# Layer 0 of a graph network: one product of the virtual columns for two chunks, and one zeroing on another queue

### What does this kernel compute?

```python
h = x
for i in range(weight.shape[0]):          # 5 layers
    m = h @ weight[i]
    msgs = m[src] * edge_attr[:, None]
    agg = jax.ops.segment_sum(msgs, dst, num_segments=n_nodes)
    h = gru_cell(agg, h, w_ih, w_hh, b_ih, b_hh)
```

### What does the change do?

Layer 0 no longer multiplies the virtual columns after every chunk. Entries named `merge` in `FIRST_LAYER` do it after chunks 1, 3, 5 and 6, and each then adds to the chunks it names; a chunk's accumulators stay open till then. The gates of chunk 0 come after chunk 3 in place of chunk 2. The load of the virtual columns is issued after the first three groups of the ring in place of after the fifth. The zeroing of the first chunk's columns (5600 KB) moves from SyncE's queue to ScalarE's, right behind that of the virtual columns and ahead of the store of the edge weights, and without a wait for the zeroing before it.

```diff
--- before.py
+++ after.py
@@ -61,8 +61,10 @@
 ZS, ZG = SG, VS // SG - 1
 ZERO_COLS = ((VB, COLS),) + tuple((c * CH, (c + 1) * CH) for c in range(NCH))
 EARLY = (NCH - 1) * CH // P
-FIRST_LAYER = (("agg", 0), ("agg", 1), ("agg", 2), ("gates", 0), ("agg", 3), ("gates", 1), ("rows", 0), ("agg", 4), ("gates", 2), ("rows", 1),
-               ("agg", 5), ("gates", 3), ("rows", 2), ("gates", 4), ("rows", 3), ("agg", 6), ("gates", 5), ("rows", 4), ("gates", 6), ("rows", 5))
+FIRST_LAYER = (("agg", 0), ("agg", 1), ("merge", (0, 1)), ("agg", 2), ("agg", 3), ("merge", (2, 3)), ("gates", 0), ("gates", 1), ("rows", 0),
+               ("agg", 4), ("gates", 2), ("rows", 1), ("agg", 5), ("merge", (4, 5)), ("gates", 3), ("rows", 2), ("gates", 4), ("rows", 3),
+               ("agg", 6), ("merge", (6,)), ("gates", 5), ("rows", 4), ("gates", 6), ("rows", 5))
+MERGES = [at for what, at in FIRST_LAYER if what == "merge"]
 assert VB + 2 * VS <= PAD_DST < COLS and KG * KGS == NT and NP >= N and VS == ZS * (ZG + 1) and AR * COLS < 2 ** 24
 
 
@@ -333,7 +335,7 @@
 
         def zero_columns(eng, z):
             lo, hi = ZERO_COLS[z]
-            if z:
+            if z >= 2:
                 eng.wait_ge(zeroed, 16 * z)
             eng.dma_start(s.a_zero[:, :, lo:hi], zero_row[:, 0:hi - lo].unsqueeze(1).to_broadcast([P, AR // P, hi - lo])).then_inc(zeroed, 16)
 
@@ -351,7 +353,6 @@
             sp.dma_start(w_hh[:, :, :], a["w_hhT"].rearrange("(f p) g -> p f g", p=P)).then_inc(w_loaded, 16)
             sp.dma_start(b_ih[:, :], a["b_ih_cols"]).then_inc(w_loaded, 16)
             sp.dma_start(b_hh[:, :], a["b_hh_cols"]).then_inc(w_loaded, 16)
-            zero_columns(sp, 1)
             sp.wait_ge(keyed, 1)
             store_words(sp, 0, key)
             sp.wait_ge(kw_out, 16 * 4)
@@ -439,13 +440,17 @@
                 enough = act.value_load(need[0:1, c:c + 1], min_val=16 * ST, max_val=16 * ST * (VS // SG))
                 for k in range(SG):
                     act.wait_ge(landed[k], enough)
-                for g in range(KGS):
+                for g in range(AG):
                     load_group(act, c * KGS + g)
-                if c:
-                    act.wait_ge(v_mm, c)
-                whole = act.value_load(need[0:1, NCH + ZG + c:NCH + ZG + c + 1], min_val=SG, max_val=VS)
-                act.wait_ge(virt_clear, 1)
-                act.dma_start(a_virt[:, :, bass.ds(whole - SG, VS)], s.a_dram[0:NT * P, bass.ds(whole + VB, VS)].rearrange("(t p) n -> p t n", p=P)).then_inc(virt_in, 16)
+                if (merge := [k for k, at in enumerate(MERGES) if at[-1] == c]):
+                    whole = act.value_load(need[0:1, NCH + ZG + c:NCH + ZG + c + 1], min_val=SG, max_val=VS)
+                    if merge[0]:
+                        act.wait_ge(v_mm, merge[0])
+                    else:
+                        act.wait_ge(virt_clear, 1)
+                    act.dma_start(a_virt[:, :, bass.ds(whole - SG, VS)], s.a_dram[0:NT * P, bass.ds(whole + VB, VS)].rearrange("(t p) n -> p t n", p=P)).then_inc(virt_in, 16)
+                for g in range(AG, KGS):
+                    load_group(act, c * KGS + g)
 
             def copy_virtual(n):
                 act.wait_ge(v_mm, n + 1)
@@ -489,6 +494,7 @@
             act.dma_start(first_i[:, :], a["dst"][0:(VS - 1) * SE + 1].rearrange("(e o) -> e o", o=1)[::SE, :], allow_slow_non_contiguous=True).then_inc(ends_in, 16)
             act.wait_ge(zero_ready, 1)
             zero_columns(act, 0)
+            zero_columns(act, 1)
             act.wait_ge(weights_in, 16 * 3)
             store_words(act, 1, raw_f[3])
             load_edges(act, "edge_type_8", raw_i[2], kinds_in)
@@ -513,15 +519,17 @@
             for what, c in FIRST_LAYER:
                 if what == "agg":
                     load_chunk(c)
-                    copy_virtual(c)
-                    copy_agg(0, c)
+                elif what == "merge":
+                    copy_virtual(MERGES.index(c))
+                    for m in c:
+                        copy_agg(0, m)
                 elif what == "gates":
                     gates(0, c)
                 else:
                     copy_rows(0, c)
             for l in range(1, LAYERS):
                 copy_rows(l - 1, NCH - 1)
-                copy_virtual(NCH + l - 1)
+                copy_virtual(len(MERGES) + l - 1)
                 copy_agg(l, 0)
                 for c in range(1, NCH):
                     copy_agg(l, c)
@@ -885,11 +893,14 @@
             for what, c in FIRST_LAYER:
                 if what == "agg":
                     gather(0, c, range(NT))
-                    pe.wait_ge(virt_in, 16 * (c + 1))
+                elif what == "merge":
+                    n = MERGES.index(c) + 1
+                    pe.wait_ge(virt_in, 16 * n)
                     if gated:
                         pe.wait_ge(gate_dve, gated * 10 - 8)
                     virtual(0, range(NT))
-                    merge(0, c, c + 1)
+                    for m in c:
+                        merge(0, m, n)
                 elif what == "gates":
                     gates(0, c, None)
                     gated = c + 1
@@ -909,8 +920,8 @@
                 for c in range(1, NCH):
                     gather(l, c, range(NT))
                     if c == 1:
-                        merge(l, 0, NCH + l)
-                    merge(l, c, NCH + l)
+                        merge(l, 0, len(MERGES) + l)
+                    merge(l, c, len(MERGES) + l)
                     gates(l, c - 1, turns(l, c - 2) if c >= 2 else None)
                 gates(l, NCH - 1, None)
                 turn(l, NCH - 2, 0)
```

### What did one profiled run look like?

One profiled execution on the slowest core, in us unless ns is written; L12 is line 12 of the kernel. 1 busy time (PEld: TensorE's weight loads), 2 busy tenths in 40 slices (PEclk: granted clock), 3 DMA queues, 4 the chain that ended last, 5 costly groups with the idle time before them and its releaser, 6 DMA issues. The chain is left out here.

```text
span 5128.6 us, 50396 instructions
## 1 busy us (share of the span) xinstructions
PE 4297.6 (84%) x13894; PEld 2523.9 (49%) x13894; DVE 1810.5 (35%) x5277; ACT 783.4 (15%) x1848; POOL 1280.7 (25%) x1317
## 2 busy tenths in 40 slices
PE   6668899999999999999799979977777167778494
PEld 3434455555554555555467745534444156554363
DVE  6660000110001001011333342336667877775203
ACT  2100010100001011000233312123333000002121
POOL 4777500000000000000000000036776177770202
PEclk9889999999999999999899989988988566668697
DMA  6892422222332332223200022247777033332132
GB/s 214 293 282 68 99 82 90 90 97 83 99 108 72 110 106 90 90 97 106 64 1 0 0 62 75 78 149 239 242 241 226 24 103 102 103 102 71 51 116 70
DMA packets 404903, 563.16 MB, mean 110 GB/s; under 512 B 72883, under 2 KB 359549, under 8 KB 404667
## 3 DMA queue, kind: packets, MB, share of 16 engines
q1 hardware_dynamic: 269388, 367.57, 22.0%
q0 software_dynamic: 59648, 115.52, 7.9%
q10 hardware_dynamic: 75759, 78.65, 5.3%
HBM read 449.08 MB, written 112.76 MB: 110 GB/s over the span
## 5 line engine op out<-in xcount | busy, mean ns | idle before, releaser
L1339 POOL DMA_INDIRECT c_rows<-k_dram,c_idx x416 | 394.2, 948 | 2955.2 <-ACT c_idx L1379 2791.9
L763 PE MATMUL bank<-a_ring,hr 128*128 128x448 f32 (+1 forms) x2100 | 816.9, 550 | 89.2 <-DMA a_ring<-a_dram 86.2
L763 PEld LDWEIGHTS bank<-a_ring,hr 128*128 128x128 f32 (+1 forms) x2100 | 403.9, 194 | 496.0 <-issue 474.5
L677 DVE SCALAR_TENSOR_TENSOR g_scratch<-bank,b_hh,g_scratch 128x448 f32<-128x448 f32 x70 | 47.8, 683 | 1605.5 <-PE bank L788 1605.5
L763 PE MATMUL bank<-a_ring,x 128*128 128x448 f32 (+1 forms) x1400 | 533.7, 542 | 2.9 <-ACT x L479 2.9
L1689 PE MATMUL bank<-d_sel,d_msg 128*128 128x128 f32 x1664 | 386.3, 388 | 152.0 <-DVE d_msg L1655 147.6
L1637 POOL DMA_INDIRECT d_rows<-v_dram,d_idx x416 | 404.3, 972 | 245.8 <-ACT d_idx L1646 134.0
L410 POOL DMA_INDIRECT a_dram<-wt,addr x416 | 410.8, 988 | 196.1 <-issue 113.6
L1689 PEld LDWEIGHTS bank<-d_sel,d_msg 128*128 128x128 f32 x1664 | 312.8, 273 | 225.6 <-issue 224.8
L763 PEld LDWEIGHTS bank<-a_ring,x 128*128 128x128 f32 (+1 forms) x1400 | 264.9, 190 | 267.4 <-issue 263.5
L788 PE MATMUL bank<-hT,w_hh 128*128 128x448 f32 x840 | 350.6, 540 | 2.9 <-DVE g_scratch L681 2.9
(11 more groups left out here) (335 smaller groups left out, 4909.1 us busy)
## 6 DMA issues: line engine op xcount, KB each, us to landing
a_ring<-a_dram SPq DMA_DIRECT2D x140, 1120.0 KB, 5.3
q_win<-q_dram SPq DMA_DIRECT2D x416, 128.0 KB, 3.6
a_dram<-zero_row SPq DMA_DIRECT2D x7, 5600.0 KB, 20.0
a_ring<-a_dram ACTq DMA_DIRECT2D x35, 1120.0 KB, 10.5
v_dram<-v_tab ACTq DMA_DIRECT2D x26, 968.0 KB
k_dram<-tab SPq DMA_DIRECT2D x25, 1000.0 KB
said<-kw_dram SPq DMA_DIRECT2D x37, 512.0 KB
x_w<-in_L_ffn_w_dram SPq DMA_DIRECT2D x16, 1024.0 KB
```

The lines of the kernel that those rows point to most:

```text
L763: mm = pe.matmul(agg_bank[n % 2][f][:, 0:CH], hr[l % 2][0:m, t, f * P:(f + 1) * P], ring[0:m, (n * KGS + g) % AG, t % KG, :], start=(t == ...
L1339: pool.indirect_dma_start(out=rows[:, k, :], out_offset=None, in_=k_dram, in_offset=bass.IndirectOffsetOnAxis(ap=idx[:, k:k + 1], axis=0)) ...
```

### What were the times without the change?

| what | value |
| --- | --- |
| time, median of 3 runs | 5134.54 us (5130.32 to 5136.93) |
| profiled execution: time, span | 5130.32 us, 5128.6 us |
| TensorE busy (matmul), share of the span | 4297.6 us, 84% |
| VectorE, GpSimd, ScalarE busy | 1810.5 us, 1280.7 us, 783.4 us |
| scatter on GpSimd (L410), busy | 410.8 us in 416 |
| gathers of layer 0: TensorE's idle time before them, for transfers | 86.2 us in 8 waits |

### Faster or slower?

New time over old: 1.0049, so close to no change.

The kernel takes 5158.68 us (median of 5 runs, 5154.35 to 5164.32) where the kernel before takes 5134.35 us in the same comparison (5 runs, 5128.08 to 5136.93). The ratio is 1.0049, with an interval of 1.0037 to 1.006: 24 us slower. The profiled execution took 5157.5 us, with a span of 5155.7 us.

A forecast was written before the change was run, and what follows sets the result against it. The prediction took layer 0, up to the load of chunk 5, to be bound by the scatter and not TensorE. It added 12 us for ScalarE's hold and 4 us for the order, about 16 us: 5150 us, range 5130 to 5166.

The forecast's parts named there:

- layer 0 waits for the scatter and not for TensorE: Layer 0 up to chunk 5's load: the scatter sets the pace; two of three dropped 11.21 us products fall into waiting.
- the gates of chunk 0 leave a wait and stand behind it: Layer 0, around chunk 3: 18 us of gates move behind the wait; after savings, about 4 us are lost.
- an earlier first scatter is given back: GpSimd's first scatter, waiting until 52.41 us, may start earlier, but loses that at 106.03 us waiting for VectorE's weights.
- ScalarE is held in issuing the store behind the larger zeroing: ScalarE's queue: a second hold of 13.56 us moves first copy, weights and scatter back by about 12 us.
- the sum of 16 us: Whole kernel: 12 us from ScalarE's longer hold plus 4 us from layer 0's order, giving 5150 us.

### Why was the prediction right, and what it mis-sized?

The main cause of the 24 us is that layer 0 can't go faster than the scatter, and the change delays the scatter and then puts work behind the wait for it. In the trace the gather of chunk 3 (its 100 matmuls) starts 14.5 us late, since its loads wait for the scatter, and from there to layer 1 it takes 10.0 us more, of 24.5 us in all. Moving the zeroing alone cost 20 us (ratio 1.0039, 1.0025 to 1.0053), the new order alone 11 us (1.0021, 1.0012 to 1.0031), and both together 24 us (1.0049).

- That layer 0 waits for the scatter and not for TensorE, so that dropped products save little: right in what follows from it. With four products of the virtual columns in place of seven, but the zeroing and the gates of chunk 0 in their old places, the time was that of the kernel before (ratio 1.0004, 0.9994 to 1.0014), and the time of the products was seen again as waiting ahead of chunk 5, 19.04 us in place of 7.59. The reading under it was too simple: of the 7.59 us that TensorE waited ahead of chunk 5, which the prediction took for the scatter's, at most 1.4 us were, since ScalarE issued the loads 1.4 us after its last copy; the rest was the load. The scatter and the work of TensorE and ScalarE were nearly level in the kernel before, so a delay of either shows in the time.
- That the gates of chunk 0 leave a wait and stand behind it: right in kind, and shown by putting them back, which took all of the 11 us away. The term was given as 4 us and measured 11 (6 to 16), and 10.0 in the trace of the whole change. The account had 18 us of gates against one saved product and its merge (13.28 us) and one more merge, less a few us of waiting for the scatter. What it left out is in part the end of chunk 5: its last loads came later, a wait of 6.83 us in place of 4.27, and 8.61 with the order alone. With the zeroing moved alone this wait was 10.23 us, and with the gates put back there was none, so the order of the loads doesn't make it; what does stays open.
- That an earlier first scatter is given back, since VectorE's weights set the pace soon after: not tested by itself. The first scatter came only 1.5 us earlier and waited for VectorE, and the thirteenth step of the scatter, which waits for VectorE before and after the change, came 15.1 us later.
- That ScalarE is held in issuing the store behind the larger zeroing, and that weights and scatter move back with it: right, and by the medians of the two runs of one part alone the larger cost, 20 us against 11. Its first copy went from 27.32 to 47.94 us. With the zeroing on the same queue, but behind all other issues, the copy was back at 28.30 us and the scatter 2.4 us late in place of 15.1. The term was given as 12 us; the scatter was 15.1 us late at the thirteenth step and the gather of chunk 3 14.5 us, and with the zeroing moved alone the time rose by 20. What was mis-sized is the hold: it was taken as 13.56 us, what SyncE had lost behind the same zeroing with the smaller one not on its queue, and it was 20.6 us. With both on one queue the two zeroings and the store took 33.1 us to issue (13.55 and 19.56) where the smaller zeroing and the store had taken 0.66 and 12.57 us. That the term still came near is partly luck: some 5.4 of the 20.6 us were regained at a later wait of VectorE's (6.90 us in place of 12.26), which the prediction didn't have.

So the sum of 16 us became 24, with both terms too small, and the measured time of 5158.68 us lies 9 us above the forecast of 5150, within its range of 5130 to 5166.

The Trainium skill says, on its page "DMA: Bandwidth & Descriptors" under "Issuing engines are not separate DMA queues", that starting transfers from several engines only saves the sequencer's time of starting them, "which is usually small relative to the DMA itself". Here it wasn't small: one store took 19.56 us to issue, as long as a zeroing of 5600 KB took from issue to landing before the change (20.0 us, the median of seven). The engine that issued it was the one that the path to the scatter ran through.

### What carries over to other kernels?

An issue behind a large transfer on the same queue can hold its engine, here for 19.56 us behind two zeroings: put large transfers last in the queue of an engine whose first computation others wait for, or on the queue of one that has nothing to compute. Before work is dropped, look at which wait ends last in its stretch; while that is a producer elsewhere (here the scatter), dropped work comes back as waiting, and a wait for a load has to be split first into what the producer takes and what the load itself takes. The place of the remaining work in the order, inside a wait or behind it, counted for more here than its amount.

### What did the runs show of the hardware?

Two zeroings of 3200 rows each, issued one behind the other on one queue, took 13.55 us to issue, 12.86 of them the second. Without the other right ahead of it, either had taken 0.66 us (the smaller on ScalarE's queue, the larger on SyncE's), and the larger as ScalarE's last transfer 1.85 us. How much a queue takes before it holds the engine was not measured, nor whether bytes or rows count.

Part of the hold was regained where it wasn't expected: at TensorE's first sets of four matmuls of 384 columns. Timeline of TensorE for the first two sets after the change, and then the first set before it:

```profile
56.31 2.77 PE L737 MATMUL bank<-a_ring 128*128 128x384 f32 x4
59.64 1.56 PE L737 MATMUL bank<-a_ring 128*128 128x384 f32 x4 [0.57 <-ACT w_in L426]
...
36.48 2.93 PE L729 MATMUL bank<-a_ring 128*128 128x384 f32 x4 [0.59 <-DMA b_hh<-in_b_hh_cols_dram]
```

One set of four is slow here (2.77 us) and the next is at 1.56 us; before the change four sets in a row took 2.92 or 2.93 us, until 50 us. From the first set to the transposes behind the fourth that makes 8.98 us (56.31 to 65.29) in place of 13.21 (36.48 to 49.69), and VectorE's wait at this place is 6.90 us in place of 12.26.

With the new order alone the first two sets took 2.93 us and the next two 1.63 and 1.56, and the granted clock (the third figure from the end) tells why. Windows of that run around the first and the third set, then two of the kernel after, in the first set and around the next three:

```profile
36.90:39.80 2.90, 2.90 (x4) 1.17 (x4) 2.90 (x13) 0.00 (x0) 0.00 (x0) 0.50 1.04 374
43.90:45.50 1.60, 1.60 (x4) 0.73 (x4) 0.00 (x0) 0.00 (x0) 0.00 (x0) 0.95 1.05 376
...
55.00:57.00 2.00, 2.00 (x10) 1.70 (x9) 1.96 (x7) 0.45 (x1) 0.76 (x1) 1.00 0.52 184
59.00:66.00 7.00, 5.19 (x17) 2.54 (x16) 3.59 (x18) 1.95 (x5) 3.83 (x4) 1.00 1.01 361
```

A slow set is one at the lower level (0.50, which is 1.2 GHz), a fast one at the upper (0.95 to 1.00, 2.4 GHz); in the run with the new order alone the clock rose behind two slow sets. The runs with the zeroing issued last and with the gates put back show 0.50 in their slow sets too. Before the change, after it, and with the zeroing alone the clock reads 1.00 even where a set takes 2.77 to 2.93 us; the same sets take as long at 0.50 elsewhere, so the record is probably wrong there. By this reading the sets start 20 us later after the change, and the clock rises behind the first of them and not behind the fourth; why it rises then isn't shown. The number of slow sets also moves single traces: with the zeroing alone the four sets took 10.42 us in place of 8.98, and the scatter of the thirteenth step was 16.7 us late in place of 15.1; with the order alone they took 10.58 us in place of 13.21, and it was 2.6 us early.
